# Maxima sixteen heads ahead, and new places in a step, in an attention and mixture-of-experts kernel

### Which function is being tuned?

```python
x = x + attn(layernorm(x))      # q, k rotated; softmax(q k^T / sqrt(8)) v, per head; then Wo, bo
x = x + ffn(layernorm(x))
# ffn: probs = softmax(xf @ w_router); gate, eidx = top_k(probs, 2); gate /= sum(gate)
#      posk = running count of each expert's tokens; keep = posk < 384
#      h = relu(expert_in @ w1 + b1); expert_out = h @ w2 + b2; y = sum(tok * gate)
```

### Which lines change?

Maxima run 16 heads ahead (before: 18), so the loop has one step less and the maxima of a batch fill exactly one step. The swapped projection and its rotation go from head 15 to the next step's start, the transpose of the first half's maxima from head 7 to head 9, that of the second from 2 to 3, and other work of a step to neighbouring heads; `norm2` of a batch goes to the next step's head 0. GpSimd's order in a step is new: the split of the first half's maxima comes first. `blank_rows` goes from the end of step 0 to step -1, behind the first split of maxima. In the last step two dummy matmuls are added and the others placed anew, the exponential of batch 6's gap and its second rows come earlier on ScalarE, and GpSimd takes batch 7's deviation between the two pairs of batch 6's row DMAs.

```diff
 
-LEAD = HEADS + 2
+LEAD = HEADS
 
...
 LOGITS, POS = 256, 320
-STEPS = range(-2, BATCHES + 2)
+STEPS = range(-1, BATCHES + 2)
 
...
                 for h in range(HEADS):
-                    if s < 0 and s * HEADS + h + LEAD >= 0 and (s < -1 or h not in (5, 10, 12, 15)):
+                    if s < 0 and s * HEADS + h + LEAD >= 0 and (s < -1 or h not in (5, 9, 11, 14)):
                         spin(bank[4], 1)
...
                         pe.wait_ge(max_ok, BATCHES * HEADS)
-                    if s == BATCHES - 1 and h in (1, 2, 3, 9, 12, 14):
+                    if s == BATCHES - 1 and h in (1, 2, 3, 9, 11, 12, 13, 14):
                         spin(bank[5], 1)
...
                         pe.wait_ge(before_ok, 1)
+                    if h == 1 and s >= 0 and live(s + 2):
+                        pe.wait_ge(qk_ev, s + 3)
+                        project_swapped(s + 2, psB)
                     if h == 1 and live(s - 1):
...
                         xn2_transpose(s - 2)
-                    if h == 2 and live(s):
+                    if h == at(s, 3, 2) and live(s):
                         max_transpose(1, s)
...
                         project_v(s + 1)
-                    if h == 5 and live(s - 2):
+                    if h == at(s, 6, 5) and live(s - 2):
                         positions(s - 2)
-                    if h == 5 and live(s):
+                    if h == at(s, 6, 5) and live(s):
                         values(s, 0)
-                    if h == 7 and live(s + 1):
-                        max_transpose(0, s + 1)
                     if h == 8 and live(s - 1) and s < BATCHES - 1:
                         o_transpose(s - 1)
-                    if h == 10 and live(s):
+                    if h == at(s, 8, 10) and live(s):
                         values(s, 1)
...
                         on_transpose(s - 1)
+                    if h == 9 and live(s + 1):
+                        max_transpose(0, s + 1)
                     if h == at(s, 12, 7) and live(s - 1):
                         project_out(s - 1)
-                    if s == BATCHES - 1 and h == 11:
+                    if s == BATCHES - 1 and h == 12:
                         xn2_transpose(s - 1)
...
                         positions(s - 1)
-                    if h == 13 and s >= -1 and live(s + 3):
+                    if h == 14 and live(s + 3):
                         pe.wait_ge(mT_ok, 2 * (s + 1) + 1)
...
                         project_qk(s + 3)
-                    if h == 13 and live(s):
+                    if h == at(s, 15, 13) and live(s):
                         values(s, 2)
-                    if h == 15 and s >= -1 and live(s + 3):
-                        pe.wait_ge(qk_ev, s + 4)
-                        project_swapped(s + 3, psB)
 
...
                 for h in range(HEADS):
+                    if s == BATCHES - 1 and h == 15:
+                        exp_gap(s - 1)
                     if live(s):
                         probs(s, h)
+                    if h == 0 and live(s - 2):
+                        norm2(s - 2)
                     if h == 1 and live(s - 2):
...
                         copy_max(1, s)
-                    if h == at(s, 3, 2) and live(s - 1):
+                    if h == at(s, 4, 2) and live(s - 1):
                         copy_o(s - 1)
-                    if h == 3 and live(s - 2):
-                        exp_gap(s - 2)
-                    if h == 4 and live(s - 2):
-                        second_rows(s - 2)
                     if h == 4 and live(s + 1):
                         copy_v(s + 1)
+                    if h == at(s, 4, 3) and live(s - 2):
+                        exp_gap(s - 2)
                     if s == -1 and h == 5:
...
                         norm1(7)
-                    if h == 8 and live(s + 1):
+                    if h == at(s, 6, 4) and live(s - 2):
+                        second_rows(s - 2)
+                    if h == 10 and live(s - 1) and s < BATCHES - 1:
+                        copy_on(s - 1)
+                    if h == 9 and live(s + 1):
                         copy_max(0, s + 1)
...
                         set_keys(1)
-                    if h == 10 and live(s - 1) and s < BATCHES - 1:
-                        copy_on(s - 1)
-                    if h == at(s, 11, 8) and live(s - 1):
+                    if h == at(s, 12, 8) and live(s - 1):
                         copy_x1(s - 1)
-                    if h == at(s, 15, 10) and live(s - 1):
+                    if s == BATCHES - 1 and h == 10:
                         norm2(s - 1)
...
             last = BATCHES - 1
-            exp_gap(last - 1)
+            second_rows(last - 1)
             copy_o_last(1)
-            second_rows(last - 1)
             copy_on(last)
...
                         V.tensor_tensor(attn_bias[:], psC[:, 0:D], bo_all[:], ALU.add).then_inc(attn_bias_ok, 1)
+                    if h == 0 and s >= 0 and live(s + 2):
+                        rotate_swapped(s + 2, psB)
                     if h == 3 and live(s - 2):
...
                         norm2_stats(s - 1)
-                    if h == 12 and s >= -1 and live(s + 3):
+                    if h == 14 and live(s + 3):
                         rotate_qk(s + 3)
-                    if h == at(s, 14, 10) and live(s - 1):
+                    if h == at(s, 15, 10) and live(s - 1):
                         shift_norm2(s - 1)
-                    if h == 15 and s >= -1 and live(s + 3):
-                        rotate_swapped(s + 3, psB)
 
...
             for s in STEPS:
+                if live(s + 1):
+                    split_max(s + 1, 0)
+                if s == -1:
+                    set_queries(1, 1).then_inc(q_set[1], 1)
+                    G.memset(QK[1][:, 0:HALF, 1].bitcast(fp32), 1.0).then_inc(k_set[1], 1)
+                    blank_rows()
                 if live(s - 2) and s < BATCHES - 1:
...
                 if s == BATCHES:
-                    dispatch(s - 2)
+                    dispatch(s - 2, (0,))
                     deviation2(s - 1)
+                    dispatch(s - 2, (1,))
                 if s == BATCHES + 1:
...
                     deviation2(s - 1)
+                if live(s):
+                    add_residual(s)
                 if live(s + 1):
                     split_max(s + 1, 1)
-                if live(s):
-                    add_residual(s)
                 if s >= -1 and live(s + 3):
                     split_rope(pool, G, s + 3)
-                if live(s + 2):
-                    split_max(s + 2, 0)
-                if s == 0:
-                    blank_rows()
-                if s == -2:
-                    set_queries(1, 1).then_inc(q_set[1], 1)
-                    G.memset(QK[1][:, 0:HALF, 1].bitcast(fp32), 1.0).then_inc(k_set[1], 1)
```

### What does the profiler show before the change?

How to read it: one execution, slowest core, us unless ns; L and a number is a source line. 1 busy time by engine, 2 the same in 40 slices (tenths; PEclk the granted TensorE clock), 3 DMA queues, 4 the chain that set the end, 5 groups by cost and what they waited for, 6 DMA issues and landing times.

```text
span 249.3 us, 5245 instructions
## 1 busy us (share of the span) xinstructions
PE 224.2 (90%) x1817; PEld 151.9 (61%) x1817; DVE 174.0 (70%) x500; ACT 127.7 (51%) x272; POOL 122.3 (49%) x200
## 2 busy tenths in 40 slices
PE   8899989999699999999999999988689899999314
PEld 2455555656456666666666664754347799999313
DVE  5878888787669898998898882653144477778234
ACT  7334467487367577686776867663122232332001
POOL 6766623172625556546647164270715357747600
PEclk9999999999979999999999999988999999999857
DMA  7334002409815506327535030310010901111178
GB/s 221 88 113 135 11 0 76 146 25 305 234 36 166 174 25 209 111 57 211 169 103 158 5 108 23 89 36 4 7 32 0 251 30 52 45 42 45 55 253 252
DMA packets 28603, 25.58 MB, mean 103 GB/s; under 512 B 3443, under 2 KB 23945, under 8 KB 28576
## 3 DMA queue, kind: packets, MB, share of 16 engines
q1 hardware_dynamic: 24384, 18.27, 25.5%
q0 software_dynamic: 2240, 4.97, 6.0%
q10 hardware_dynamic: 1952, 1.99, 2.5%
HBM read 10.56 MB, written 8.64 MB: 77 GB/s over the span
## 4 chain that ended last, share of the span: by engine, by line
PE 69%; DMA 9%; issue 6%; DVE 5%; POOL 5%; SPq 3%; ACT 3%; POOLq 0%; DVEq 0%; ACTq 0%
PE bank L420 15%; PE bank L457 11%; PE bank L674 8%; PE bank L376 6%; PE bank L388 5%; PE bank L425 4%; DMA QK<-mT 3%; DMA P<-pairs 3%; POOL rows L1188 2%; SPq L306 2%; PE bank L656 2%; PE bank L660 2%; PE bank L657 2%; PE bank L403 2%; PE bank L509 2%
## 5 line engine op out<-in xcount | busy, mean ns | idle before, releaser
L917 DVE TENSOR_REDUCE negmax<-bank 128x2 f32<-128x512 f32 x128 | 83.0, 685 | 12.4 <-PE bank L425 11.7
L706 ACT ACTIVATE P<-bank 128x512 f32<-128x512 f32 x128 | 71.9, 594 | 29.4 <-PE bank L420 27.7
L420 PE MATMUL bank<-QK 64*128 64x256 f32 x256 | 56.7, 317 | 5.5 <-DMA QK<-mT 2.2
L425 PE MATMUL bank<-QK 62*128 62x256 f32 x256 | 57.0, 316 | 0.0
L420 PEld LDWEIGHTS bank<-QK 64*128 64x128 f32 x256 | 37.5, 188 | 26.6 <-issue 14.4
L1188 POOL DMA_INDIRECT rows<-pay,dest x32 | 32.1, 1004 | 34.2 <-DVE pay L986 26.6
L425 PEld LDWEIGHTS bank<-QK 62*128 62x128 f32 x256 | 37.4, 187 | 4.2 <-issue 2.8
L457 PE MATMUL bank<-P,VA 128*32 128x256 f32 x512 | 36.0, 401 | 0.8 <-ACT P L706 0.8
L376 PE MATMUL bank<-idle 128*128 128x512 bf16 x93 | 28.0, 415 | 1.2 <-DVE one L989 1.2
L1277 POOL DMA_INDIRECT pairs<-P,token x24 | 23.4, 976 | 10.3 <-issue 6.0
L674 PE MATMUL bank<-w2s,P 128*128 128x128 f32 x192 | 23.3, 276 | 0.1
(11 more groups left out here) (142 smaller groups left out, 335.4 us busy)
## 6 DMA issues: line engine op xcount, KB each, us to landing
QK<-parts SPq DMA_DIRECT2D x48, 128.0 KB
w1s<-w SPq DMA_DIRECT2D x8, 256.0 KB, 5.0
w2s<-w SPq DMA_DIRECT2D x8, 256.0 KB, 5.4
pairs<-blank SPq DMA_DIRECT2D x4, 512.0 KB, 3.7
QK<-rows SPq DMA_DIRECT2D x9, 195.0 KB, 3.6
rows<-blank POOLq DMA_DIRECT2D x2, 780.0 KB, 7.2
xin<-x SPq DMA_DIRECT2D x8, 128.0 KB, 3.6
P<-pairs SPq DMA_DIRECT2D x4, 256.0 KB, 5.1
```

Of the source, the lines that this page charges most:

```text
L420: return mm(score_ps[h % 2][:, T * t:T * t + T], q[head_rows(b), h, 1, 128 * t:128 * t + 128], q[head_rows(b), h, 0, :], start=True, stop= ...
L425: return mm(max_bank(b * HEADS + h)[:, T * t:T * t + T], q[used, h, 0, 128 * t:128 * t + 128], q[used, h, 1, :], start=True, stop=True)
L706: fn(P[:, h % 8], score_ps[h % 2][:], ACT.Exp, scale=float(HD) ** -0.5).then_inc(prob_ok, 1)
L917: V.tensor_reduce(negmax[:, h // HALF, :, h % HALF], max_bank(g)[:].rearrange("p (t k) -> p t k", t=TILES), axis=AX.X, op=ALU.max, negate= ...
```

### How long did it take before?

| quantity | before |
|---|---|
| time, median of 3 runs | 252.97 us (251.66 to 254.72) |
| the profiled execution | 251.13 us, span 249.3 us |
| busy share of the span | PE 90%, VectorE 70%, ScalarE 51%, GpSimd 49% |
| one maximum reduction on VectorE (L917) | 685 ns, 128 times |
| granted TensorE clock, 45 to 65 / 65 to 85 / 85 to 105 us | 1.00 / 0.91 / 1.00 |
| granted TensorE clock, 145 to 160 / 160 to 175 / 175 to 190 us | 1.00 / 0.89 / 1.00 |
| PE busy, 85 to 125 us | 39.64 of 40 us |
| PE busy, 160 to 190 us | 25.67 of 30 us |

### Did it help?

New time over old: 0.9543, so faster.

The changed kernel takes 241.70 us (241.60 to 241.90, 4 runs), the kernel before 252.75 us (251.66 to 254.72); the ratio is 0.9543, with a 95% interval of 0.9488 to 0.9598. The profiled execution took 241.60 us with a span of 239.8 us, against 249.3 us.

The account below looks back on a forecast made before the run. TensorE was taken to bound the attention stage, so gains must come where it stands still or runs slowly. Terms of -4.0, -1.2, -0.5, -0.8 and +1.8 us sum to -4.7 us: 248.3 us, range 243.5 to 252.8.

Parts of the forecast that it names:

- the prologue: Before the first scores: two maxima less run alone, 0.7 us of VectorE each, but return as step 6 matmuls: -0.5 us.
- the work inside full steps: Attention stage, 85 to 125 us: TensorE is busy 39.64 of 40 us, so moving work inside a full step gives little.
- the charge for thinner slack: Blank rows fly beside the first stores of maxima, and each store has one or two heads less until its scores: +1.8 us.
- the blank rows: Start of step 2: sending them in step -1 removes TensorE's 2.2 us wait and the 1.8 us clock loss: about -4.0 us.
- The last step: Clock fell to 0.89 there; new dummy matmuls and the later transpose may return some: -0.8 us.
- the tail: After batch 7's statistics: deviation between batch 6's row DMA pairs removes a 1.9 us wait, but later DMAs leave -1.2 us.
- the stall move to step 0: Strongest counter-case: 4 us stall at step 0, six steps waiting 0.7 us each: about 254 us, 256 if the clock falls.
- the danger that the last dispatch would then wait for expert 0's load: Tail: two row DMAs and expert 0's load come later, so the dispatch may wait for that load; counted within -1.2 us.

### Why the prediction missed

**Where the 6.6 us come from.** The forecast of 248.3 us was too high because four terms were off on the same side: the prologue (0.5 us forecast, 2.8 measured), the work inside full steps (put at nothing, 2.1 measured), the charge for thinner slack (1.8 us, nothing measured) and the blank rows (4.0 us, 5.35 by medians). The last step adds 0.6 us to that (0.8 forecast, 1.4 measured beside the moved blank rows), and the tail takes 1.5 us off (1.2 us forecast, 0.3 us lost). The measured sizes compare the profiled executions of the changed kernel and of the kernel before with the blank rows alone moved, by one mark in each step (the start of ScalarE's copy of v); only that of the blank rows compares medians.

**The main cause was named: the place of the blank rows.** The kernel sends 1.75 MB of blank rows to DRAM in two DMAs of 780 KB and one of 192 KB. Where they left at 55 us, they flew beside six moves of q and k and a small store of maxima; the moves took 5.68 us to issue instead of 4.02, the store stood behind them and took 7.99 us to land, and TensorE waited 2.2 us for it at the start of step 2 and then ran at half clock (a grant of 0.50 from 68.5 to 70.5 us, 1.2 of 2.4 GHz; sixteen matmuls took 1.86 us for 1.00). The slow landing is enough by itself: with a lead of 16 alone the blank rows left 3 us behind the first of the moves, these took 4.03 us, and the store still took 8.91 us to land and made TensorE wait 1.8 us. Sent at about 29 us in the changed kernel the blank rows delay no matmul. Undone there, this alone costs 7.2 us (248.92 against 241.70); done alone in the kernel before, it gives 5.35 us by medians (247.58 against 252.93), and 2.9 us against the seven quickest of that kernel's 25 executions. So half to two thirds of the gain of 11.05 us goes by this one move. It does not simply add to the rest: the lead alone took 248.45 us, and lead and blank rows together 248.33; in the profiled execution of the two together no store was waited for, but the clock fell in step 0 and that step took 1.4 us longer, for a reason that stays open. While the late store was in flight, the 16 DMA engines were 96% busy. That fits the Trainium skill, "Trainium Kernel Development and Optimization", Key Constraints, which says that DMAs issued by the SyncE, ScalarE and GpSimd queues run on the same 16 engines and interleave.

**The forecast of 4.0 us for it was right for one execution and too small for the median.** It added a wait of 2.2 us and a clock loss of 1.8 us, both from the profiled execution. The step did shrink by 3.74 us when the blank rows alone moved, profiled execution against profiled execution. But the one before took 251.13 us, and the median is 252.93. That the stall differs from one execution to the next, by how the transfers happen to meet, is inferred: only one execution of each kernel was profiled. What supports it is the spread: 7.7 us in 25 executions of the kernel before, 1.3 us in ten with the blank rows alone moved.

**The charge of 1.8 us for thin slack was wrong.** The prediction said that the blank rows would now fly beside the first stores, and that each store had a head or two less until its scores. In the changed kernel no matmul waits for a store of maxima: the store for step 2 is issued at 55.74 us, and that step starts at about 61 us. Nor did the stall move to step 0, where the prediction feared it.

**The prologue gave 2.8 us, not 0.5.** The two lone maxima were charged 0.7 us each and then mostly taken back as matmuls of step 6. Each such head lasted 0.75 us, and the step from 5 to 6 grew by 0.1 us only, so nearly nothing came back. That would leave 1.4 us, but with the lead alone the mark of step 0 came only 0.9 us earlier (37.27 us for 38.18), and with the blank rows moved too 1.25 us (37.02 for 38.27). Another 0.9 us comes from the swapped projection, which left the prologue: with it put back alone, the mark comes at 36.42 us instead of 35.50. The other 0.6 to 0.9 us are not assigned.

**"Moving work about inside a full step gives little" failed too.** That TensorE was busy for 39.64 of 40 us was read as a floor. It was none: from step 0 to step 6 the changed kernel needs 2.1 us less, and two matmuls can run at once, as the rows below show. With a lead of 18, heads 14 and 15 worked out scores of batch s beside maxima of batch s+2, which lie in the same 64 rows (the kernel gives even and odd batches one half of the 128 each); with a lead of 16 the maxima are always of batch s+1, in the other 64 rows. Head 14 in TensorE's timeline (L420 are scores, L425 are maxima), before:

```profile
84.18 0.38 PE L420 MATMUL bank<-QK 64*128 64x256 f32 x1
84.40 0.28 PE L425 MATMUL bank<-QK 62*128 62x256 f32 x1
84.52 0.28 PE L420 MATMUL bank<-QK 64*128 64x256 f32 x1
84.64 0.28 PE L425 MATMUL bank<-QK 62*128 62x256 f32 x1
```

and after:

```profile
75.18 0.27 PE L420 MATMUL bank<-QK 64*128 64x256 f32 x1
75.18 0.28 PE L425 MATMUL bank<-QK 62*128 62x256 f32 x1
75.29 0.28 PE L420 MATMUL bank<-QK 64*128 64x256 f32 x1
75.30 0.28 PE L425 MATMUL bank<-QK 62*128 62x256 f32 x1
```

Before, the four start one after the other; after, in pairs, as the other heads did before too. Two heads take 0.67 us (74.84 to 75.51, heads 13 and 14) instead of 1.15 (84.18 to 85.33, heads 14 and 15), 0.48 us per step. The Trainium skill, "TensorEngine Tiling (Array Packing)", Tiling Modes, states that different tiles of the array can load weights and multiply in parallel, and counts two tiles of 64 rows; the start times agree. But the lead alone did not shorten the steps: with the blank rows moved and only the lead and the transposes it forces changed, the kernel took 248.33 us against 247.58, and three steps took 52.59 us against 51.97. With all new places three steps take 51.14 us, and 50.05 us when the swapped projection alone goes back to its old place. So the pairs free TensorE, and what turns that into shorter steps must lie in the other new places (GpSimd's order, the heads of the values and transposes). This is by exclusion; which of them carry it was not tried one by one. In the changed kernel the chain of waits runs through ScalarE and VectorE around head 4 of a step, where TensorE waits (for `onehot` 1.5 us in four waits):

```profile
66.41 0.59 ACT O L747
67.00 0.29 ACT VA L725
67.31 0.21 ACT e L778
67.56 1.15 DVE negmax L920 x2
68.71 0.17 DVE hit L973 x2
```

**The last step was about right, but not by the reason given.** The forecast of 0.8 us counted on the new dummy matmuls and the later transpose. From the mark of step 6 to the last copy of O it went from 30.44 to 29.51 us, with a clock of 1.00 where it had fallen before (0.89 from 160 to 175 us). But with the lead alone, at otherwise old places and with the old dummy matmuls, the profiled execution already had a clock of 1.00 there and took 29.88 us (29.87 with the blank rows moved too). So in these executions more than half came with the lead; the dummy matmuls by themselves were not tried.

**The tail's 1.2 us did not come.** Batch 7's deviation now starts 0.09 us after its statistics instead of 1.88, but the prediction had named the danger that the last dispatch would then wait for expert 0's load, and it does: the dispatch starts 8.83 us after the statistics, before 9.20. With the old order put back alone the kernel takes 241.59 us, the same as 241.70 within its spread.

**The sum.** Between the kernel with the blank rows alone moved (span 245.8 us) and the changed one (239.8 us) the marks give 2.8 us in the prologue, 2.1 us from step 0 to step 6, 1.4 us in the last step (there the clock was 0.77) and 0.3 us back behind it: 6.0 us. With 5.35 us for the blank rows that is 11.35 us, against 11.2 us between the medians of 252.93 and 241.70 us.

### What carries over to other kernels?

A spread of one per cent between executions, beside a wait for a DMA, can mean that the wait changes from one execution to the next: do not size it from one profile, and look for the bulk transfer that flies beside the small one. The spread alone does not prove it: with a lead of 16 and the blank rows moved it was still 3.75 us in ten executions, and the profiled one of them had no wait for a store. Move bulk transfers without a deadline to a stretch in which no short transfer is awaited. And a TensorE that was busy for 39.64 of 40 us was not at its floor here: look whether neighbouring matmuls that use half of the rows start together or one after the other.

### What did the runs show that was not expected?

- The issue of DMAs slows down, not only their flight: six moves took 4.02 us to issue with the blank rows out of the way, 4.03 us where these began 3 us after the moves, 5.68 us where they began 1.2 us after, and 8.21 us where both began at the same time (51.5 us).
- Where the clock fell, a stall cost about 1.6 us more than its wait. In the changed kernel with the blank rows late again a wait of 5.2 us made 6.8 us between two marks, with a granted clock of 0.94 and 0.89 in the two stretches of 20 us around it; in the kernel before 2.2 us made 3.7. With the lead alone, at a clock of 1.00, a wait of 1.8 us made 1.5 us between the same marks, against the kernel with lead and blank rows moved.
- The lead and the place of the blank rows do not add up: each alone took the median from 252.93 us to about 248 us (248.45 and 247.58), both together to 248.33.
- Which batch's maxima stand beside a batch's scores decides whether these matmuls run in pairs: 0.67 or 1.15 us for two heads.
